# A GELU that is applied twice, and a weight split that moves from ScalarE and GpSimd to VectorE

## The chip, the cores and the metric

The kernel runs on the 8 cores of one Trainium2 chip. Each core takes 4 of the 32 sequences of the batch and all weights, and no core waits for another. The metric is the time of the slowest core in microseconds (us). On a core, TensorE (PE) multiplies matrices into PSUM, VectorE (DVE), ScalarE (ACT) and GpSimd (POOL) work on elements, and SyncE (SP) starts the transfers from HBM.

## The reference

A decoder layer: causal self-attention, cross-attention to a context, and a mixture of experts with soft slots. Only the last part is touched. Its core, with E = 8 experts, S = 128 slots each, D = 256 and a hidden width HID = 1024:

```
logits = jnp.einsum('bnd,esd->bnes', xn, sn)
dispatch = jax.nn.softmax(logits, axis=1)
combine = jax.nn.softmax(logits.reshape(b, n, e * s), axis=-1)
slots = jnp.einsum('bnd,bnes->besd', xn, dispatch)
h = jnp.einsum('besd,edh->besh', slots, w1) + b1[None, :, None, :]
h = jax.nn.gelu(h, approximate=False)
eo = jnp.einsum('besh,ehd->besd', h, w2) + b2[None, :, None, :]
out = jnp.einsum('bmd,bnm->bnd', eo.reshape(b, e * s, DIM), combine)
```

## The kernel before

The program has two blocks. `attention_and_routing` is the first half of the span and is left as it is. `experts` is the second half: a loop over the 8 experts on every engine, each engine with its own instruction stream, tied together by counting semaphores. Its instructions stand in the order in which the code is written, engine by engine; nothing reorders them.

Matrix products are made from rounded operands in three passes. An fp32 tensor a is split into a_hi, which is a rounded to the type fp32r, and a_lo = a - a_hi; a product a b is then a_hi b_hi + a_lo b_hi + a_hi b_lo. So every operand has to be rounded by one instruction and subtracted by another before TensorE can use it.

For one expert e the work is:

- **Layer 1** (`layer_1`, L1539). h has 1024 hidden rows in 8 groups m of 128, by 512 slot columns (4 sequences of 128 slots). A group is six matmuls of 128x512 into one of three PSUM banks p_h[m % 3]. From m = 3 on, a group waits until ScalarE has read the bank's last contents.
- **GELU** (`gelu`, L1732). ScalarE reads the bank and writes h, fp32, 128x512, into one of two buffers of h. From the third group on it waits until VectorE has done with that buffer.
- **The split of h** (`split_h`, L1637 and L1639). VectorE rounds h into h_hi and subtracts to h_lo, 128x512 each, group by group.
- **The split of w2.** ScalarE rounds the expert's second weights (`round_w2`, L1736, 128x2048) between its GELUs of groups 1 and 2, and GpSimd subtracts (L1785, 128x2048). The split of the next expert's w1 is ScalarE's L1736 (w_hi) and VectorE's `leave_w1` (L1643), during layer 2.
- **Layer 2** (`layer_2`, L1554). Four groups, one for each sequence b, of 24 matmuls of 128x256. The first one takes up h group by group as the splits come in. VectorE adds the bias (`add_bias`, L1652) into eo, GpSimd splits eo (`split_eo`, L1778 and L1780), and a combine group (`combine_batch`, L1570) of three matmuls adds the sequence to the output through VectorE's `add_to_y` (L1656).
- **In between**, TensorE makes the next expert's logits (L1502), transposes its dispatch weights (L1510) and fills its slots (L1520). VectorE shifts the logits (`shift`, L1605 to L1615) and normalises (L1619 to L1623); ScalarE takes the exponentials (L1705, L1719) and rounds the slots (L1725). GELU and exponential need different tables, so ScalarE loads one twice per expert. GpSimd splits the combine weights (L1769, L1771) after the exponential.

TensorE's order for an expert is: logits of the next, layer 1 (with the combine group of the last sequence of the expert before behind group 0, in the last expert behind group 1), layer 2 of sequences 0 and 1, transposes, layer 2 of sequence 2, combine 0, the two slot fills, combine 1, layer 2 of sequence 3, combine 2. SP loads an expert's w1 and w2 into one raw buffer each as soon as the expert before has been split.

## Time and profile before

| | |
|---|---|
| time, median of 3 runs | 465.23 us (464.82 to 480.36) |
| the profiled execution's own time | 461.13 us |
| its span, slowest core (core 1) | 459.3 us |
| spans of all cores | 455.0 to 459.3 us |
| busy: PE, DVE, ACT, POOL | 399.7, 307.8, 203.3, 152.8 us |

The page of the profile gives the busy time of each engine, the costliest groups of instructions and, in its part 4, the chain of work that ended last, followed back from the last instruction. Further views of the trace give that chain in order of time, the instructions of one engine in a stretch of time, and the busy times and the granted clock of TensorE in given stretches. Matmuls overlap, so what a group of them costs is read from the chain or from the distance of starts, not from the sum of durations. The granted clock is given as a share of full speed, 2.4 GHz; the lower level is 1.2 GHz, a share of 0.5.

### The profile page before, as it was taken

To read this page: it belongs to the slowest core of one execution; us is meant where nothing else is said; L and a number is where in the kernel's file an instruction comes from. 1 tells how busy PE (TensorE), PEld (TensorE's weight loads), DVE (VectorE), ACT (ScalarE), POOL (GpSimd) and SP (SyncE) were. 2 spreads that over 40 slices of the span, in tenths; PEclk is the share of its full clock that TensorE was granted. 3 is DMA by queue.
4 is the path that set the end of the run, shared out by engine and by line. 5 is a ranking of instruction groups with operands and counts; after the bars stand their busy time and mean duration, and the time that the engine had idled before them with its cause. 6 is when DMAs were issued, how large, how long until landed. Compare 5 with 4: busy or idle time off the path is not lost.

```text
span 459.3 us, 7408 instructions; the slowest of 8 cores (455.0 to 459.3 us)
## 1 busy us (share of the span) xinstructions
PE 399.7 (87%) x2796; PEld 336.4 (73%) x2796; DVE 307.8 (67%) x573; ACT 203.3 (44%) x357; POOL 152.8 (33%) x151
## 2 busy tenths in 40 slices
PE   1878898968999999669799898998998989989985
PEld 0667787845767676447697896996987969969874
DVE  6656656566576773656867768658668588686664
ACT  3534535642344446415533624454435245445430
POOL 6740404072020000211354244514633545246430
PEclk9998989997899999959899899898998999989998
DMA  8822051121010000211220231132202211320001
GB/s 198 199 69 69 15 146 28 38 101 39 1 36 19 19 2 9 86 28 75 93 91 13 91 105 32 61 105 91 81 24 93 97 20 80 104 91 2 0 2 36
DMA packets 17415, 28.56 MB, mean 62 GB/s; under 512 B 10860, under 2 KB 13596, under 8 KB 15204
## 3 DMA queue, kind: packets, MB, share of 16 engines
q1 hardware_dynamic: 17380, 28.09, 20.6%
q8 instruction: 22, 0.36, 0.3%
q14 instruction: 13, 0.11, 0.1%
HBM read 24.40 MB, written 0.41 MB: 54 GB/s over the span
## 4 chain that ended last, share of the span: by engine, by line
PE 34%; DVE 13%; ACT 6%; issue 2%; ACTq 0%
PE ex_p_e L1554 20%; DVE ex_h_hi L1637 9%; PE ex_p_h L1539 6%; DVE ex_h_lo L1639 4%; ACT ex_h L1732 3%; ACT ex_w_hi L1736 2%; PE ex_p_c L1570 2%; PE ex_p_x L1520 2%; PE ex_p_l L1520 2%; PE ex_p_l L1502 2%; PE ex_p_l L1510 1%; DVE ex_y L1656 0%; DVE ex_slots_lo L1629 0%; ACT ex_slots_hi L1725 0%; PE ex_p_c L1564 0%
## 5 line engine op out<-in xcount | busy, mean ns | idle before, releaser
L1732 ACT ACTIVATE ex_h<-ex_p_h,b 128x512 f32<-128x512 f32 x64 | 43.4, 690 | 84.9 <-DVE ex_h_lo L1639 44.8
L1554 PE MATMUL ex_p_e<-ex_w_hi,ex_h_hi 128*128 128x256 f32 x256 | 74.9, 293 | 0.9 <-DVE ex_h_lo L1639 0.9
L1554 PE MATMUL ex_p_e<-ex_w_hi,ex_h_lo 128*128 128x256 f32 x256 | 73.9, 289 | 0.0
L1554 PE MATMUL ex_p_e<-ex_w_lo,ex_h_hi 128*128 128x256 f32 x256 | 73.7, 288 | 0.0
L1637 DVE CAST ex_h_hi<-ex_h 128x512 fp32r<-128x512 f32 x64 | 58.7, 917 | 16.5 <-ACT ex_h L1732 16.4
L1539 PE MATMUL ex_p_h<-ex_slots_hi,w_hi 128*128 128x512 f32 x128 | 53.0, 414 | 17.0 <-ACT ex_h L1732 17.0
L1785 POOL TENSOR_TENSOR ex_w_lo<-w_raw,ex_w_hi 128x2048 fp32r<-128x2048 f32 x8 | 37.1, 4634 | 47.9 <-ACT ex_w_hi L1736 47.9
L1539 PE MATMUL ex_p_h<-ex_slots_lo,w_hi 128*128 128x512 f32 x128 | 52.6, 411 | 0.0
L1539 PE MATMUL ex_p_h<-ex_slots_hi,w_lo 128*128 128x512 f32 x128 | 52.4, 409 | 0.0
L1554 PEld LDWEIGHTS ex_p_e<-ex_w_hi,ex_h_hi 128*128 128x128 f32 x256 | 50.9, 199 | 1.9 <-DVE ex_h_lo L1639 1.3
L1554 PEld LDWEIGHTS ex_p_e<-ex_w_hi,ex_h_lo 128*128 128x128 f32 x256 | 50.7, 198 | 0.6
L1554 PEld LDWEIGHTS ex_p_e<-ex_w_lo,ex_h_hi 128*128 128x128 f32 x256 | 50.5, 197 | 0.0
L1639 DVE TENSOR_TENSOR ex_h_lo<-ex_h,ex_h_hi 128x512 fp32r<-128x512 f32 x64 | 45.0, 704 | 2.2
L1539 PEld LDWEIGHTS ex_p_h<-ex_slots_hi,w_hi 128*128 128x128 f32 x128 | 24.7, 193 | 25.4 <-ACT ex_h L1732 20.5
L984 DVE TENSOR_REDUCE c_nmax<-p_s 100x1 f32<-100x361 f32 x64 | 32.8, 529 | 13.9 <-PE p_s L699 13.0
L1778 POOL CAST ex_eo_hi<-ex_eo 128x258 fp32r<-128x258 f32 x30 | 27.4, 912 | 33.1 <-DVE ex_eo L1652 32.7
L1221 ACT ACTIVATE eT<-p_e 120x400 f32<-120x400 f32 (+1 forms) x48 | 24.0, 505 | 32.1 <-PE p_e L715 32.0
L1652 DVE TENSOR_TENSOR ex_eo<-ex_p_e,b 128x256 f32<-128x256 f32 x32 | 13.6, 425 | 34.8 <-PE ex_p_e L1554 31.3
L1539 PEld LDWEIGHTS ex_p_h<-ex_slots_lo,w_hi 128*128 128x128 f32 x128 | 25.1, 196 | 6.1
L1539 PEld LDWEIGHTS ex_p_h<-ex_slots_hi,w_lo 128*128 128x128 f32 x128 | 24.9, 195 | 5.0
L699 PE MATMUL p_s<-c_kT,qm_hi 128*100 128x362 f32 x64 | 23.9, 393 | 4.0 <-DVE c_nmax L984 2.8
L715 PE MATMUL p_e<-qm_hi,c_kT 128*120 128x400 f32 (+1 forms) x48 | 24.3, 506 | 0.0
(275 smaller groups left out, 880.0 us busy)
## 6 DMA issues: line engine op xcount, KB each, us to landing
w_raw<-in_ffn_w_dram SPq DMA_DIRECT2D x16, 1024.0 KB, 5.8
shared<-in_ctx_t_dram SPq DMA_DIRECT2D x4, 362.0 KB, 4.0
b<-in_ffn_b_dram SPq DMA_DIRECT2D x8, 128.0 KB, 3.0
w_raw<-in_ffn_slots_dram SPq DMA_DIRECT2D x1, 1024.0 KB, 7.1
qm_hi<-s_q_hi SPq DMA_DIRECT2D x16, 50.0 KB, 2.0
qm_lo<-s_q_lo SPq DMA_DIRECT2D x16, 50.0 KB, 2.0
qm_hi<-c_q_hi SPq DMA_DIRECT2D x16, 50.0 KB, 2.0
qm_lo<-c_q_lo SPq DMA_DIRECT2D x16, 50.0 KB, 2.0
```

The lines of the kernel that those rows point to most:

```text
L699: pe.matmul(p_s[h % 2][0:S, 0:SCP], qm_hi[:, (B + b) % 3, t, a, :], c_kT[:, b, t, :], start=True, stop=True).then_inc(c_s_made, 1)
L715: mm = pe.matmul(to, c_kT[:, b, t, keys], q.rearrange("p a s -> p (a s)"), start=False, stop=n == 1)
L984: dve.tensor_reduce(c_nmax[:, t, a:a + 1], p_s[h % 2][0:S, 0:SC], X, ALU.max, negate=True).then_inc(c_max_ready, 1)
L1221: act.activation(eT[0:nk, u % ER].rearrange("k h q -> k (h q)"), p_e[u % 2][0:nk, 0:HP * S], ACT.Exp).then_inc(c_e_ready, 1)
L1520: mm = pe.matmul(to[:, b * P:(b + 1) * P], xn_tokens[:, b, c * P:(c + 1) * P], dispatchT[:, b, :], start=True, stop=True)
L1539: mm = pe.matmul(p_h[m % 3][:, 0:R], w[:, c, cols], a[:, c, :], start=n == 0, stop=n == 3 * DC - 1)
L1554: mm = pe.matmul(p_e[b % 2][:, 0:D], a[:, m, rows], w[:, m, :], start=m == 0 and n == 0, stop=m == HC - 1 and n == 2)
L1637: dve.tensor_copy(h_hi[:, m, :], h[:, m % 2, :]).then_inc(h_split, 1)
L1639: dve.tensor_tensor(h_lo[:, m, :], h[:, m % 2, :], h_hi[:, m, :].bitcast(F32), ALU.subtract).then_inc(h_split, 1)
L1732: act.activation(h[:, m % 2, :], p_h[m % 3][:, 0:R], ACT.Gelu, bias=b1[:, e, m:m + 1]).then_inc(h_ready, 1)
L1778: pool.tensor_copy(eo_hi[:, b, :], eo[:, b, :]).then_inc(eo_split, 1)
L1785: pool.tensor_tensor(w2_lo[:].rearrange("p a b -> p (a b)"), w2_raw[:].rearrange("p a b -> p (a b)"), w2_hi[:].rearrange("p a b -> p (a b) ...
```

## The change

ScalarE applies the GELU to each bank twice: once into h, fp32, as before, and once into h_hi, of the rounded type. VectorE's rounding of h is gone, and it only subtracts. h has three buffers. The split of w2, rounding and subtraction, is now two VectorE instructions ahead of the first group of h; ScalarE's and GpSimd's parts of it are gone. The semaphores count accordingly: h_ready counts two for each group, h_split one, and the wait for the end of the expert before (e_made), ahead of which h_hi must not be overwritten, now also stands in ScalarE's stream.

```
-        h = sb("h", [P, 2, R])
+        h = sb("h", [P, 3, R])
...
                 if m >= 3:
-                    pe.wait_ge(h_ready, HC * e + m - 2)
+                    pe.wait_ge(h_ready, 2 * (HC * e + m - 2))
...
                     if b == 0:
-                        pe.wait_ge(h_split, 2 * (HC * e + m) + 2)
+                        pe.wait_ge(h_split, HC * e + m + 1)
...
             def split_h(e, m):
-                dve.wait_ge(h_ready, HC * e + m + 1)
+                dve.wait_ge(h_ready, 2 * (HC * e + m) + 2)
                 if m == 0 and e:
                     dve.wait_ge(e_made, B * e)
-                dve.tensor_copy(h_hi[:, m, :], h[:, m % 2, :]).then_inc(h_split, 1)
-                dve.wait_ge(h_split, 2 * (HC * e + m) + 1)
-                dve.tensor_tensor(h_lo[:, m, :], h[:, m % 2, :], h_hi[:, m, :].bitcast(F32), ALU.subtract).then_inc(h_split, 1)
+                dve.tensor_tensor(h_lo[:, m, :], h[:, (HC * e + m) % 3, :], h_hi[:, m, :].bitcast(F32), ALU.subtract).then_inc(h_split, 1)
+
+            def split_w2(e):
+
+                dve.wait_ge(w2_in, 16 * (e + 1))
+                if e:
+                    dve.wait_ge(e_made, B * e)
+                flat = lambda t: t[:].rearrange("p a b -> p (a b)")
+                dve.tensor_copy(flat(w2_hi), flat(w2_raw)).then_inc(w2_split, 1)
+                dve.wait_ge(w2_split, e + 1)
+                dve.tensor_tensor(flat(w2_lo), flat(w2_raw), flat(w2_hi).bitcast(F32), ALU.subtract).then_inc(w2_lost, 1)
...
                 if more:
                     shift(e + 1)
+                split_w2(e)
                 for m in range(HC):
                     split_h(e, m)
...
             def gelu(e, m):
                 act.wait_ge(h_made, HC * e + m + 1)
-                if m >= 2 or e:
-                    act.wait_ge(h_split, 2 * (HC * e + m - 1))
-                act.activation(h[:, m % 2, :], p_h[m % 3][:, 0:R], ACT.Gelu, bias=b1[:, e, m:m + 1]).then_inc(h_ready, 1)
+                if m >= 3 or e:
+                    act.wait_ge(h_split, HC * e + m - 2)
+                if m == 0 and e:
+                    act.wait_ge(e_made, B * e)
+                act.activation(h[:, (HC * e + m) % 3, :], p_h[m % 3][:, 0:R], ACT.Gelu, bias=b1[:, e, m:m + 1]).then_inc(h_ready, 1)
+                act.activation(h_hi[:, m, :], p_h[m % 3][:, 0:R], ACT.Gelu, bias=b1[:, e, m:m + 1]).then_inc(h_ready, 1)
...
                 for m in range(HC):
                     gelu(e, m)
-                    if m == 1:
-                        round_w2(e)
...
             for e in range(E):
-                pool.wait_ge(w2_split, e + 1)
-                pool.tensor_tensor(w2_lo[:].rearrange("p a b -> p (a b)"), w2_raw[:].rearrange("p a b -> p (a b)"),
-                                   w2_hi[:].rearrange("p a b -> p (a b)").bitcast(F32), ALU.subtract).then_inc(w2_lost, 1)
```

VectorE's stream from the shift on, where layer 1 of an expert begins. Before, each group of h is a rounding and a subtraction:

```order
L1605 TENSOR_REDUCE over<-ex_p_l 128x4 [waits ex_l_made]
L1609 TENSOR_TENSOR shared<-ex_p_l,over 128x400 [waits ex_d_shifted,ex_dT_made]
L1615 TENSOR_TENSOR shared<-ex_p_l,ex_nmax_row 128x400 [waits ex_c_ready]
L1637 CAST ex_h_hi<-ex_h 128x512 [waits ex_e_made,ex_h_ready]
L1639 TENSOR_TENSOR ex_h_lo<-ex_h,ex_h_hi 128x512 [waits ex_h_split]
L1656 TENSOR_TENSOR ex_y<-ex_p_c,ex_y 100x258 [waits ex_c_made]
L1637 CAST ex_h_hi<-ex_h 128x512 [waits ex_h_ready]
L1639 TENSOR_TENSOR ex_h_lo<-ex_h,ex_h_hi 128x512 [waits ex_h_split]
```

The same place of VectorE's stream in the changed kernel:

```order
L1605 TENSOR_REDUCE over<-ex_p_l 128x4 [waits ex_l_made]
L1609 TENSOR_TENSOR shared<-ex_p_l,over 128x400 [waits ex_d_shifted,ex_dT_made]
L1615 TENSOR_TENSOR shared<-ex_p_l,ex_nmax_row 128x400 [waits ex_c_ready]
L1645 CAST ex_w_hi<-w_raw 128x2048 [waits ex_e_made,w2_in]
L1647 TENSOR_TENSOR ex_w_lo<-w_raw,ex_w_hi 128x2048 [waits ex_w2_split]
L1637 TENSOR_TENSOR ex_h_lo<-ex_h,ex_h_hi 128x512 [waits ex_e_made,ex_h_ready]
L1664 TENSOR_TENSOR ex_y<-ex_p_c,ex_y 100x258 [waits ex_c_made]
L1637 TENSOR_TENSOR ex_h_lo<-ex_h,ex_h_hi 128x512 [waits ex_h_ready] x7
L1660 TENSOR_TENSOR ex_eo<-ex_p_e,b 128x256 [waits ex_eo_split,b2_in,ex_e_made]
```

The two instructions on w2 stand between the shift and the first h_lo, and the roundings of h are gone.

ScalarE's stream from the table load for the GELU on, before; ex_w_hi is w2 rounded:

```order
L1732 ACT_TABLE_LOAD [waits ex_h_split]
L1732 ACTIVATE ex_h<-ex_p_h,b 128x512 [waits ex_h_made]
L1732 ACTIVATE ex_h<-ex_p_h,b 128x512 [waits ex_h_split,ex_h_made]
L1736 CAST ex_w_hi<-w_raw 128x2048 [waits w2_in,ex_e_made]
L1732 ACTIVATE ex_h<-ex_p_h,b 128x512 [waits ex_h_split,ex_h_made] x6
L1705 ACT_TABLE_LOAD
```

The same place of ScalarE's stream in the changed kernel:

```order
L1743 ACT_TABLE_LOAD [waits ex_e_made,ex_h_split]
L1743 ACTIVATE ex_h<-ex_p_h,b 128x512 [waits ex_h_made]
L1744 ACTIVATE ex_h_hi<-ex_p_h,b 128x512
L1743 ACTIVATE ex_h<-ex_p_h,b 128x512 [waits ex_h_split,ex_h_made]
L1744 ACTIVATE ex_h_hi<-ex_p_h,b 128x512
L1743 ACTIVATE ex_h<-ex_p_h,b 128x512 [waits ex_h_split,ex_h_made]
L1744 ACTIVATE ex_h_hi<-ex_p_h,b 128x512
```

Every GELU has a second one behind it, the rounding of w2 is gone, and the waits that the code has ahead of the first GELU stand at the table load.

## Rows read from the trace of the kernel before

**Rows 1.** Busy time by stretch (start:end, length, then each engine, clock, DMA share, GB/s)

```profile
210.56:242.04 31.48, 28.68 (x181) 26.18 (x180) 22.61 (x32) 14.39 (x17) 13.78 (x12) 0.95 0.18 67
242.04:366.57 124.53, 116.20 (x729) 105.14 (x729) 89.21 (x132) 57.59 (x68) 51.86 (x45) 0.95 0.21 72
366.57:396.83 30.26, 27.77 (x183) 25.03 (x183) 22.93 (x33) 14.41 (x17) 13.00 (x12) 1.00 0.22 75
396.83:426.89 30.06, 27.96 (x177) 25.11 (x177) 22.08 (x32) 14.40 (x17) 12.23 (x10) 0.94 0.12 40
426.89:449.69 22.80, 20.57 (x126) 17.82 (x125) 14.21 (x21) 9.03 (x11) 9.55 (x9) 1.00 0.00 1
```

**Rows 2.** The chain in order of time, experts 2 and 5 (start us, us, what)

```profile
273.17 1.41 PE ex_p_h L1539 x6
...
279.46 4.38 DVE ex_h_hi L1637
...
294.23 0.44 PE ex_p_l L1510 x4
...
297.51 0.36 PE ex_p_c L1570 x3
297.88 0.89 PE ex_p_x L1520 x8
...
300.02 2.81 PE ex_p_e L1554 x24
...
303.19 1.09 PE ex_p_l L1502 x6
...
390.05 0.36 PE ex_p_c L1570 x3
```

**Rows 3.** Instructions of VectorE in order of time, expert 2 (start us, us, instruction)

```profile
274.38 0.56 DVE L1615 TENSOR_TENSOR ex_lag_c<-ex_p_l,ex_nmax_row 128x400 f32<-128x400 f32 x1
...
284.47 0.42 DVE L1637 CAST ex_h_hi<-ex_h 128x512 fp32r<-128x512 f32 x1
284.93 0.69 DVE L1639 TENSOR_TENSOR ex_h_lo<-ex_h,ex_h_hi 128x512 fp32r<-128x512 f32 x1
...
294.60 2.28 DVE L1643 TENSOR_TENSOR w_lo<-w_raw,w_hi 128x2048 fp32r<-128x2048 f32 x1
```

**Rows 4.** Instructions of GpSimd in order of time, expert 2; idle time before in brackets

```profile
272.73 0.74 POOL L1780 TENSOR_TENSOR ex_eo_lo<-ex_eo,ex_eo_hi 128x258 fp32r<-128x258 f32 x1
278.92 4.63 POOL L1785 TENSOR_TENSOR ex_w_lo<-w_raw,ex_w_hi 128x2048 fp32r<-128x2048 f32 x1 [5.45 <-ACT ex_w_hi L1736]
```

**Rows 5.** Costliest groups of the page: count, busy us, mean ns, idle before

```profile
L1637 DVE CAST ex_h_hi<-ex_h 128x512 fp32r<-128x512 f32 x64 | 58.7, 917 | 16.5 <-ACT ex_h L1732 16.4
L1785 POOL TENSOR_TENSOR ex_w_lo<-w_raw,ex_w_hi 128x2048 fp32r<-128x2048 f32 x8 | 37.1, 4634 | 47.9 <-ACT ex_w_hi L1736 47.9
```

**Rows 6.** Busy time by stretch around the end of layer 1, expert 2

```profile
282.90:285.40 2.50, 0.42 (x3) 0.01 (x1) 2.43 (x4) 0.69 (x1) 0.65 (x1) 1.00 0.00 0
285.40:289.40 4.00, 4.00 (x15) 3.52 (x16) 3.86 (x9) 2.92 (x4) 0.00 (x0) 0.58 0.71 262
```

**Rows 7.** Instructions of ScalarE in order of time, expert 2

```profile
267.69 0.69 ACT L1725 ACTIVATE ex_slots_hi<-ex_p_x,gamma_col 128x512 fp32r<-128x512 f32 x1 [3.48 <-PE ex_p_x L1520]
...
274.60 0.69 ACT L1732 ACTIVATE ex_h<-ex_p_h,b 128x512 f32<-128x512 f32 x1 [4.03 <-PE ex_p_h L1539]
...
278.74 1.27 ACT L1732 ACTIVATE ex_h<-ex_p_h,b 128x512 f32<-128x512 f32 x2
...
288.55 1.28 ACT L1705 ACT_TABLE_LOAD   x1
```

**Rows 8.** DMA issues: count, KB each, median us from issue to landing

```profile
w_raw<-in_ffn_w_dram SPq DMA_DIRECT2D x16, 1024.0 KB, 5.8
```

**Rows 9.** Instructions of VectorE and GpSimd in order of time, expert 5

```profile
387.14 2.45 DVE L1643 TENSOR_TENSOR w_lo<-w_raw,w_hi 128x2048 fp32r<-128x2048 f32 x1
...
387.39 2.46 POOL L1778 CAST ex_eo_hi<-ex_eo 128x258 fp32r<-128x258 f32 x1
```

More of the change, by code:

```diff
@@ L1531, in layer_1 @@
                 if m >= 3:
-                    pe.wait_ge(h_ready, HC * e + m - 2)
+                    pe.wait_ge(h_ready, 2 * (HC * e + m - 2))
                 elif e:
-                    pe.wait_ge(h_ready, HC * (e - 1) + M3[m])
+                    pe.wait_ge(h_ready, 2 * (HC * (e - 1) + M3[m]))
                 cols = slice(m * P, (m + 1) * P)
@@ L1736, in round_w @@
                 act.copy(hi.rearrange("p a b -> p (a b)"), raw[:].rearrange("p a b -> p (a b)")).then_inc(split, 1)
-            def round_w2(e):
-                if e:
-                    act.wait_ge(e_made, B * e)
-                round_w(e, w2_raw, w2_hi[:], w2_in, w2_split)
             round_slots(0, 0)
```

## The prediction

> **What bounds the kernel now.** The change touches only the experts' stage, the second half of the span, so I read the busy times by stretch for it first. From the first matmul of expert 0's layer 1 each expert takes about 31 us: 31.48 for expert 0, 124.53 for experts 1 to 4, 30.26 and 30.06 for experts 5 and 6, and 22.80 for expert 7 up to the end of its third layer-2 group [rows 1]. TensorE is busy for over 90% of it, so what counts is how much of a period TensorE itself needs.
>
> The chain in order of time gives that, piece by piece. Six matmuls of one layer-1 group take 1.41 us, the 24 of one layer-2 group 2.81, the four transposes 0.44, one combine group 0.36, each of the two slot fills 0.89, the next expert's logits 1.09 [rows 2]. With eight layer-1 groups, four layer-2 groups and four combine groups this is 11.28 + 11.24 + 0.44 + 1.44 + 1.78 + 1.09 = 27.27 us. The period has almost 4 us more, and the same chain shows where: VectorE's rounding of h takes 4.38 us at 279.46 [rows 2].
>
> That rounding is a 0.42 us instruction [rows 3]. It starts at 279.46, inside GpSimd's subtraction for w2_lo (278.92, 4.63 us, to 283.55), and ends with it, at 283.84 [rows 2, 4]. Every expert has this pair: the 58.7 us of the 64 roundings are 56 of 0.42 and eight of 4.38, as many as GpSimd's long subtractions [rows 5]. The long subtraction holds up VectorE's work on SBUF. TensorE then has no free bank of p_h. In the 2.50 us from 282.90 it is busy for 0.42, and when it goes on its granted clock is 0.58 of full speed over 4.00 us, so for most of them at the lower level of 1.2 GHz, where it was 1.00 (2.4 GHz) in the stall [rows 6]. So the stall costs idle time and then slow matmuls. In expert 5 the clock stayed at 1.00 [rows 1], yet its period is 3 us over 27.27, as h_lo came late for layer 2; the late VectorE is the root in either case.
>
> **The change part by part.** I count from t = 0 at the first layer-1 group of an expert (273.17 in expert 2 [rows 2]).
>
> GpSimd loses 4.63 us per expert. What follows there, the split of combine, waits for ScalarE's exponential anyway, so GpSimd itself gains no time on the path. What goes is the hold on VectorE: 4.38 - 0.42 = 3.96 us per expert.
>
> VectorE loses eight roundings of 0.42 and gets a rounding and a subtraction of 128x2048. The subtraction is the form of leave_w1, 2.28 us [rows 3]. A wide rounding on VectorE is in no row: from below it can't be under the 0.42 of a quarter of its width, from above 2.28, since a subtraction reads one operand more; I take 4 x 0.42 = 1.68, as it is the same operation. They stand behind the shift, which ends at 274.94, t = 1.77 [rows 3], so the split ends at 1.77 + 1.68 + 2.28 + 0.07 = 5.8 and h_lo of group 0 (0.69) at 6.5. (By the Trainium skill's page "VectorE: DVE Perf Modes", the section on the perf-mode tier table, an fp32 copy of 2048 elements from SBUF takes 1.23 us; by that, an estimate, the split would end at 5.35 and the sum would be the same.)
>
> ScalarE loses the 128x2048 rounding and applies the GELU twice. Two GELUs in a row take 1.27 us, the second 0.58 behind the first; with the rounded type written, one 128x512 instruction takes 0.69 as well [rows 7]. From above the pair costs 2 x 0.69 + 0.02 = 1.40, from below 1.27; I take 1.27, the row of just that. Either is no more than TensorE's 1.41 per group.
>
> Now the waits. Pair 0 runs from t = 1.43 (274.60 [rows 7]) to 2.70, pairs 1 and 2 behind their groups at 3.20 and 4.61; they need no split as h now has three buffers. Pair 3 wants group 3 (6.00) and h_lo 0 (6.5), and ends at 7.8. TensorE needs bank 0 back for group 6 at 0.36 + 6 x 1.41 = 8.82: 1.0 us to spare, and 0.4 with the wide rounding at its upper bound. Behind h_lo 0 stands add_to_y (0.43), then h_lo 1 by 7.55 and h_lo 2 by 8.2; pairs 4 to 6 follow each other to 11.65, pair 7 runs from 11.67 to 12.94, h_lo 7 ends at 13.65. Layer 2's first group wants it with its last three matmuls, at 11.64 + 7/8 x 2.81 = 14.10. So 0.45 to spare; with pairs of 1.40 it is 0.1 too late, 0.8 us over eight experts. On these rows the whole stall goes.
>
> Edits at no cost. ScalarE's table load (1.28 us [rows 7]) now also waits for the end of the last expert's layer 2; combine, logits and layer-1 group 0 cover it (0.36 + 1.09 + 1.41 = 2.86, in expert 7 without logits 1.77), without cover it would cost 1.28 per expert. The load of the next w2 is released by the split, at t = 5.8 in place of about 10.4; it takes 5.8 us [rows 8] and is wanted at 27.27 + 1.77, with the loads ahead of it on SP's queue unchanged. For expert 0 the first w2 comes in long before.
>
> What is late next. The exponentials and with them GpSimd's split of combine and eo come 0.58 us later against TensorE, behind the second GELU, while TensorE is faster. Expert 5, the period without slow clock, shows what this meets: leave_w1 runs from 387.14 to 389.59, and a rounding of eo of sequence 1, issued at 387.39, takes 2.46 and ends 0.26 behind it, at 389.85 [rows 9]. There eo of sequence 0 had just been done. Half a microsecond later its subtraction (0.74 [rows 4]) falls behind leave_w1 instead and, held in the same way, ends some 0.6 behind it, at about 390.2; TensorE takes up that sequence at 390.05 [rows 2]. I take 0.15 us for seven experts, 1.0 in all; from below 0, from above, with both halves of the split behind leave_w1, 389.85 + 0.74 + 0.1 = 390.7, so 0.65 x 7 = 4.6.
>
> The sum: expert 0, which has no combine of an expert before, 31.48 - 26.91 = 4.57; experts 1 to 4 124.53 - 109.08 = 15.45; expert 5 2.99; expert 6, without logits, 30.06 - 26.18 = 3.88; expert 7 22.80 - (11.28 + 0.36 + 8.43) = 2.73. That is 29.6, less 1.0: 28.6 us. The profiled execution took 461.13 us for a span of 459.3, so it would take 432.5. The median of the runs shown is 465.23, 4.1 above the profiled one; against it the forecast is 436.5 us.
>
> **The rivals.** First, part of the stall stays: the wide rounding runs as long as the blocked one does now (4.38 for 1.68), as something else holds it. That uses the 1.0 us to spare and costs 1.7 per expert, some 14 us: 450. For it speaks that any work of GpSimd at t = 1.8 to 5.8 would do this; against it that GpSimd's last work ahead ends at 273.47 (t = 0.3) [rows 4] and then waits for ScalarE until after layer 1.
>
> Second, the gain is given back in whole: the work stays on the two engines that hold each other up, and VectorE is occupied for 3.96 us by the split where it was held for 3.96. If the place within the period did not matter, only the eight roundings, 8 x (0.42 - 0.07) = 2.8 us in a chain that no longer bounds, would be won, and with a stall of some 3 us per expert left the time would be about 458. The Trainium skill's page "Perfetto Trace Analysis", section "Optimizing Scalar/DVE Operations", speaks for this: it says that GpSimd and VectorE share a read port, so that moving work between them might not help. By that rule alone the forecast is 458. The trace speaks against: VectorE is free at the new place, waiting for pairs 0 to 2, and was wanted at the old one.
>
> Third, slower: the split, now ahead of all h_lo, stands in their way. Break-even is at a split of 3.96 + 1.0 + 3.7 = 8.7 us. Were both of its instructions held for 4.38 us, as the rounding of h now is, it would take 1.68 + 2.28 + 8.76 = 12.7 and the time would be 465 + 8 x 4 = 497. Only a GpSimd operation of that length could do it, and the long one is gone.
>
> **How the numbers follow.** Forecast 0.75 (its own range 431 to 442: the absolute time from the profiled one or the median, the eo wait between 0 and 4.6); stall left in part 0.12; given back in whole 0.05; slower 0.04; more gained than summed, below 430, 0.04. The range goes from 430 into the first rival, to 446. A difference under 2% can't be told from none here: faster than 455.9 is 0.91, within 2% 0.05, slower 0.04.
>
> **What would show it.** Right: VectorE's 128x2048 rounding under 2 us at t = 1.8 and no instruction of it near 4 us; two GELUs per group about 0.58 apart; experts' periods near 27.3 us with the granted clock near 1.00 throughout; TensorE's wait for ScalarE ahead of layer-1 groups gone. A wait of the combine group on GpSimd's eo split would show the term of 1.0 right. Wrong: a layer-1 wait on the second GELU, a layer-2 wait on h_lo 7, or a stretch of experts at 1.2 GHz without a stall ahead of it.

## The result, and the profile after

The changed kernel takes 437.54 us (median of 4 runs, 434.04 to 438.99) against 465.02 us for the kernel before: a ratio of 0.9405, with a 95% interval of 0.933 to 0.9479. One of the four runs of the kernel before (480.36 us) was in a slower state that some executions of any kernel show, and the ratio leaves it out. The forecast was 436.5 us. The profiled execution took 436.64 us for a span of 434.8, on core 1; before it was 461.13 and 459.3.

The busy times on the page of the changed kernel, then the granted clock of TensorE in its 40 slices:

```profile
PE 389.4 (90%) x2796; PEld 329.9 (76%) x2796; DVE 278.4 (64%) x525; ACT 226.7 (52%) x413; POOL 118.1 (27%) x143
...
PEclk9898989998799999995899999999999999999899
```

GpSimd falls from 152.8 to 118.1 us, which is mostly the eight long subtractions (37.1 us); VectorE falls by 29 us, as it is no longer held eight times, while the 64 roundings of 0.42 that go and the eight splits of 1.22 + 2.29 that come nearly cancel; ScalarE rises by 23. That is an average over the whole kernel. The busy times by stretch tell what it is worth, with the same columns and stretches as [rows 1] (experts 1 to 5 in one, as they are alike):

```profile
211.64:238.56 26.92, 26.92 (x181) 24.70 (x180) 18.48 (x26) 17.32 (x24) 7.93 (x10) 1.00 0.23 79
238.56:375.13 136.57, 136.57 (x912) 125.60 (x911) 93.71 (x135) 87.14 (x120) 41.22 (x51) 1.00 0.25 83
375.13:401.37 26.24, 26.24 (x177) 24.05 (x177) 18.38 (x26) 16.32 (x24) 7.40 (x9) 1.00 0.13 46
401.37:425.13 23.76, 21.83 (x125) 18.91 (x125) 11.03 (x15) 12.96 (x19) 8.12 (x8) 0.93 0.00 1
...
404.20:406.08 1.88, 0.00 (x0) 0.03 (x1) 1.88 (x2) 1.25 (x2) 1.74 (x1) 1.00 0.00 0
406.08:410.00 3.92, 3.92 (x12) 3.21 (x13) 1.35 (x3) 0.92 (x2) 0.00 (x0) 0.58 0.01 2
```

Expert 0 takes 26.92 us (31.48 before), experts 1 to 5 take 136.57 / 5 = 27.31 each, expert 6 takes 26.24. In all of these TensorE is busy for the whole stretch, at a granted clock of 1.00. Expert 7 is the exception: 23.76, one microsecond *more* than the 22.80 of before. The last two rows lie inside it: TensorE is idle for 1.88 us, and then works for 3.92 us at a granted clock of 0.58.

The four savings are 31.48 - 26.92 = 4.56, then 124.53 + 30.26 - 136.57 = 18.22, then 30.06 - 26.24 = 3.82, and 22.80 - 23.76 = -0.96. Their sum is 25.64. The experts' stage began at 211.64 in this execution and at 210.56 in that of before, in a half of the program that the change does not touch; with these 1.08 us, and 0.06 at the end, the difference of 24.5 us between the two profiled executions is whole.

The chain in order of time for an expert in the middle has none of VectorE in layer 1 any more. The six-matmul pieces of [rows 2] stand together without a gap:

```profile
265.88 1.40 PE ex_p_h L1539 x6
...
267.63 9.79 PE ex_p_h L1539 x42
277.42 5.71 PE ex_p_e L1554 x48
```

VectorE at the same place, in order of time. The shift ends at 267.64, 1.76 us into layer 1, where [rows 3] had 1.77; the two instructions on w2 follow it, then the first subtraction of h, the last one of the expert, and the subtraction for the next w1:

```profile
267.08 0.56 DVE L1615 TENSOR_TENSOR ex_lag_c<-ex_p_l,ex_nmax_row 128x400 f32<-128x400 f32 x1
267.56 1.22 DVE L1645 CAST ex_w_hi<-w_raw 128x2048 fp32r<-128x2048 f32 x1
268.82 2.29 DVE L1647 TENSOR_TENSOR ex_w_lo<-w_raw,ex_w_hi 128x2048 fp32r<-128x2048 f32 x1
271.02 0.68 DVE L1637 TENSOR_TENSOR ex_h_lo<-ex_h,ex_h_hi 128x512 fp32r<-128x512 f32 x1
...
278.76 0.69 DVE L1637 TENSOR_TENSOR ex_h_lo<-ex_h,ex_h_hi 128x512 fp32r<-128x512 f32 x1 [0.71 <-ACT ex_h_hi L1744]
...
283.51 2.76 DVE L1651 TENSOR_TENSOR w_lo<-w_raw,w_hi 128x2048 fp32r<-128x2048 f32 x1
```

The wide rounding takes 1.22 us, the subtraction 2.29, and nothing on VectorE in these rows takes four microseconds. ScalarE in order of time shows the doubled GELU, the second 0.58 us behind the first:

```profile
267.31 0.69 ACT L1743 ACTIVATE ex_h<-ex_p_h,b 128x512 f32<-128x512 f32 x1 [1.50 <-PE ex_p_h L1539]
267.89 0.69 ACT L1744 ACTIVATE ex_h_hi<-ex_p_h,b 128x512 fp32r<-128x512 f32 x1
```

What goes wrong in expert 7 stands in the chain:

```profile
401.03 0.44 DVE ex_eo L1660
401.52 1.69 POOL ex_eo_hi L1783
403.29 2.66 POOL ex_eo_lo L1785
406.08 0.57 PE ex_p_c L1570 x3
406.65 9.94 PE ex_p_h L1539 x36
```

GpSimd splits eo of the last sequence of expert 6, which TensorE's combine group in expert 7 needs. This rounding takes 0.40 and this subtraction 0.74 where nothing holds them (the rows of the added wait, below, show both); here they take 1.69 and 2.66. VectorE in the same stretch:

```profile
401.73 1.22 DVE L1645 CAST ex_w_hi<-w_raw 128x2048 fp32r<-128x2048 f32 x1
402.98 2.37 DVE L1647 TENSOR_TENSOR ex_w_lo<-w_raw,ex_w_hi 128x2048 fp32r<-128x2048 f32 x1
```

Each GpSimd instruction ends a little behind the VectorE instruction that it overlaps: 403.21 against 402.95, and 405.95 against 405.35. Expert 7 has no logits behind it and so no shift ahead of the split. VectorE begins on w2 as soon as layer 2 of expert 6 is done, just when GpSimd needs to read SBUF, and TensorE waits, as its waits show:

```profile
PE ex_p_c L1570 <- POOL ex_eo_lo L1785: 1.9, 1, 1.9
```

It is the only wait of TensorE that the view lists from the start of the experts' stage to the end of this stretch (425.13), and it stands, with 1.9 us, in the traces of all eight cores.

### The profile page after: what moved, and what is told of

The parts are those of the page before. It is cut to its first block, busy times and chain, and to the rows that moved or that the text cites. A ratio compares the mean times of both kernels' runs of the same rounds, so it can differ in the third digit from the quotient of the medians.

```text
span 434.8 us, 7407 instructions; the slowest of 8 cores (429.9 to 434.8 us)
## 1 busy us (share of the span) xinstructions
PE 389.4 (90%) x2796; PEld 329.9 (76%) x2796; DVE 278.4 (64%) x525; ACT 226.7 (52%) x413; POOL 118.1 (27%) x143
## 4 chain that ended last, share of the span: by engine, by line
PE 50%; POOL 1%; DVE 1%; issue 0%; ACT 0%
PE ex_p_e L1554 21%; PE ex_p_h L1539 20%; PE ex_p_c L1570 2%; PE ex_p_x L1520 2%; PE ex_p_l L1520 2%; PE ex_p_l L1502 2%; PE ex_p_l L1510 1%; POOL ex_eo_lo L1785 1%; POOL ex_eo_hi L1783 0%; DVE ex_y L1664 0%; DVE ex_eo L1660 0%; DVE ex_slots_lo L1629 0%; ACT ex_slots_hi L1734 0%; PE ex_p_c L1564 0%; DVE x_all L1671 0%
## 5 line engine op out<-in xcount | busy, mean ns | idle before, releaser
L1554 PE MATMUL ex_p_e<-ex_w_hi,ex_h_hi 128*128 128x256 f32 x256 | 72.5, 283 | 0.0
L1554 PE MATMUL ex_p_e<-ex_w_hi,ex_h_lo 128*128 128x256 f32 x256 | 71.9, 281 | 0.0
L1554 PE MATMUL ex_p_e<-ex_w_lo,ex_h_hi 128*128 128x256 f32 x256 | 71.8, 281 | 0.0
L1637 DVE TENSOR_TENSOR ex_h_lo<-ex_h,ex_h_hi 128x512 fp32r<-128x512 f32 x64 | 43.5, 698 | 26.6 <-ACT ex_h_hi L1744 26.5
L1539 PE MATMUL ex_p_h<-ex_slots_hi,w_hi 128*128 128x512 f32 x128 | 51.0, 399 | 0.0
L1554 PEld LDWEIGHTS ex_p_e<-ex_w_hi,ex_h_lo 128*128 128x128 f32 x256 | 48.3, 188 | 0.4
L1554 PEld LDWEIGHTS ex_p_e<-ex_w_hi,ex_h_hi 128*128 128x128 f32 x256 | 48.3, 189 | 0.3
L1554 PEld LDWEIGHTS ex_p_e<-ex_w_lo,ex_h_hi 128*128 128x128 f32 x256 | 48.3, 188 | 0.0
L1744 ACT ACTIVATE ex_h_hi<-ex_p_h,b 128x512 fp32r<-128x512 f32 x64 | 43.6, 681 | 0.0
L1774 POOL CAST ex_combine_hi<-ex_combine 128x400 fp32r<-128x400 f32 x8 | 4.2, 519 | 118.4 <-ACT ex_combine L1728 118.4
L1783 POOL CAST ex_eo_hi<-ex_eo 128x258 fp32r<-128x258 f32 x30 | 27.6, 921 | 26.6 <-DVE ex_eo L1660 26.6
L1539 PEld LDWEIGHTS ex_p_h<-ex_slots_lo,w_hi 128*128 128x128 f32 x128 | 24.5, 191 | 5.9
L1539 PEld LDWEIGHTS ex_p_h<-ex_slots_hi,w_hi 128*128 128x128 f32 x128 | 24.5, 191 | 5.3
L1785 POOL TENSOR_TENSOR ex_eo_lo<-ex_eo,ex_eo_hi 128x258 fp32r<-128x258 f32 x30 | 24.0, 801 | 2.4
```

What stands on the lines that cost most here:

```text
L1539: mm = pe.matmul(p_h[m % 3][:, 0:R], w[:, c, cols], a[:, c, :], start=n == 0, stop=n == 3 * DC - 1)
L1554: mm = pe.matmul(p_e[b % 2][:, 0:D], a[:, m, rows], w[:, m, :], start=m == 0 and n == 0, stop=m == HC - 1 and n == 2)
L1637: dve.tensor_tensor(h_lo[:, m, :], h[:, (HC * e + m) % 3, :], h_hi[:, m, :].bitcast(F32), ALU.subtract).then_inc(h_split, 1)
L1744: act.activation(h_hi[:, m, :], p_h[m % 3][:, 0:R], ACT.Gelu, bias=b1[:, e, m:m + 1]).then_inc(h_ready, 1)
L1783: pool.tensor_copy(eo_hi[:, b, :], eo[:, b, :]).then_inc(eo_split, 1)
L1785: pool.tensor_tensor(eo_lo[:, b, :], eo[:, b, :], eo_hi[:, b, :].bitcast(F32), ALU.subtract).then_inc(eo_split, 1)
```

## The experiments

The theory is that one thing made the stall of before: GpSimd's 4.63 us subtraction held VectorE's work on SBUF at the end of layer 1. I call it the hold. Its rivals: that it was the *load* on VectorE (the eight roundings of h, which the doubled GELU takes away), that it was the *place* of the split in VectorE's stream, and that it was the third buffer of h. Each ratio below is to runs of the kernel before taken beside it, so ratios compare better across the rows than times do. The period of an expert, from the first layer-1 matmul of one expert to that of the next, for an expert in the middle:

| kernel | time, us | ratio to before, 95% | period, us |
|---|---|---|---|
| before | 461.8 to 465.0 | 1 | 31.1 |
| changed | 437.54 | 0.9405 [0.933, 0.9479] | 27.31 |
| changed, second time | 437.61 | 0.9469 [0.9431, 0.9507] | |
| GELU twice alone | 453.33 | 0.9794 [0.9743, 0.9845] | 29.86 |
| split of w2 on VectorE alone | 437.49 | 0.9462 [0.9416, 0.9508] | 27.66 |
| the same, at the old place | 443.08 | 0.9608 [0.9532, 0.9684] | 28.46 |
| changed, w2_lo back on GpSimd | 439.28 | 0.9502 [0.947, 0.9535] | 28.03 |
| changed, split at the old place | 434.87 | 0.9413 [0.9371, 0.9456] | 27.32 |
| changed, two buffers of h | 436.37 | 0.945 [0.9401, 0.9499] | 27.40 |
| changed, with a wait in expert 7 | 434.46 | 0.9387 [0.9355, 0.942] | |
| the same, second time | 432.91 | 0.9378 [0.9334, 0.9421] | |
| with the wait, w2_lo made twice | 445.40 | 0.9638 [0.9577, 0.9698] | 28.76 |

### The GELU alone

The GELU is applied twice and h has three buffers, as in the changed kernel; the split of w2 goes back to ScalarE and GpSimd.

```diff
-                split_w2(e)
...
+                    if m == 1:
+                        round_w2(e)
...
+                pool.wait_ge(w2_split, e + 1)
+                pool.tensor_tensor(w2_lo[:].rearrange("p a b -> p (a b)"), w2_raw[:].rearrange("p a b -> p (a b)"),
```

> One half of the change alone: the GELU is applied twice, VectorE only subtracts, h has three buffers, but w2 is rounded by ScalarE behind GELU group 1 and subtracted by GpSimd as before. The theory of the hold (GpSimd's long subtraction during layer 1 is the root): the hold of some 4 us stays, on h_lo of group 2 now; the third buffer and the missing roundings let layer 1 go on, but h_lo comes late for layer 2, by about 1.9 us per expert: 449 us, so about half of the gain. The rival theory of the load (VectorE simply had too much to do in layer 1, and the eight roundings of 0.42 us are what the change won): nearly the whole gain, 434 to 438. If the hold were all and the roundings and the buffer worth nothing, 465.

Measured: 453.33 us, 0.9794, some 4 us more than the 449 expected. The period is 29.86, of which TensorE is busy for 28.54:

```profile
273.18:303.04 29.86, 28.54 (x184) 25.28 (x183) 18.52 (x25) 18.68 (x25) 12.95 (x12) 1.00 0.23 76
```

VectorE's row shows three subtractions of h, 0.69 us each when alone, in 5.24:

```profile
280.63 5.24 DVE L1637 TENSOR_TENSOR ex_h_lo<-ex_h,ex_h_hi 128x512 fp32r<-128x512 f32 x3 [2.27 <-ACT ex_h_hi L1733]
```

and GpSimd's row shows what they stand against:

```profile
279.51 4.61 POOL L1786 TENSOR_TENSOR ex_w_lo<-w_raw,ex_w_hi 128x2048 fp32r<-128x2048 f32 x1 [6.03 <-ACT ex_w_hi L1737]
```

In the chain the first of the three is a piece of its own:

```profile
280.63 4.05 DVE ex_h_lo L1637
```

It ends at 284.68, 0.56 us behind GpSimd's, at 284.12. Without any rounding of h on VectorE two thirds of the stall stay, so that load is not its cause. What is held is now a subtraction, which reads two operands from SBUF; before it was a rounding, which reads one. The Trainium skill's page "SBUF — State Buffer", section "Who interferes with whom", says that VectorE and GpSimd share a pair of ports as an exclusive lock, and that whoever comes first keeps it for a whole instruction. The rows agree that one of the two waits, in this direction and, in expert 7, in the other one. On the order they agree here, where GpSimd's instruction starts at 279.51 and VectorE's at 280.63; in expert 7 GpSimd's rounding starts at 401.52 by its row, 0.21 us ahead of VectorE's at 401.73, and is still the one that is held, so the order of the recorded starts does not settle it there.

The remaining stall of 29.86 - 27.31 = 2.55 us per expert was larger than the 1.9 that I had expected, so this half is worth about a third of the gain. Of the 2.55 us 0.13 + 0.58 - 0.36 = 0.35 are in layer 2, where the first combine group waits 0.13 us for GpSimd's split of eo and takes 0.58. Of the other 2.2 most is the hold's, as ScalarE stands idle for 1.85 us, until the held work frees a buffer, ahead of its GELU of group 5. But ScalarE has the doubled GELU and the rounding of w2 in this kernel, and that rounding (1.91 us from 277.53) stands in the chain ahead of the held piece; no run separates its share.

### The split of w2 alone

The split goes to VectorE ahead of the first group, as in the changed kernel; ScalarE applies the GELU once, VectorE rounds and subtracts h, and h has two buffers, all as before.

```diff
-        h = sb("h", [P, 3, R])
+        h = sb("h", [P, 2, R])
...
-                dve.tensor_tensor(h_lo[:, m, :], h[:, (HC * e + m) % 3, :], h_hi[:, m, :].bitcast(F32), ALU.subtract).then_inc(h_split, 1)
+                dve.tensor_copy(h_hi[:, m, :], h[:, m % 2, :]).then_inc(h_split, 1)
+                dve.wait_ge(h_split, 2 * (HC * e + m) + 1)
+                dve.tensor_tensor(h_lo[:, m, :], h[:, m % 2, :], h_hi[:, m, :].bitcast(F32), ALU.subtract).then_inc(h_split, 1)
...
-                act.activation(h_hi[:, m, :], p_h[m % 3][:, 0:R], ACT.Gelu, bias=b1[:, e, m:m + 1]).then_inc(h_ready, 1)
```

> The other half alone: VectorE splits w2 ahead of the first group of h, GpSimd and ScalarE no longer do, but the GELU is applied once, VectorE rounds and subtracts h, and h has two buffers. The theory of the hold: with the split done at 5.3 us of layer 1 and 1.06 us per group, h_lo of group 7 ends at about 14.3 us, where TensorE wants it at 14.1, so 0.2 us per expert are lost and the new wait at the start of expert 7 stays: 438 to 441, nearly the whole gain. The rival theory of the load: VectorE now has 3.5 us more in layer 1 than before and no less elsewhere, so the time stays at 455 to 465.

Measured: 437.49 us, 0.9462, which is the time of the whole change. One period:

```profile
263.67:291.33 27.66, 27.62 (x183) 25.03 (x183) 22.04 (x35) 12.81 (x16) 8.38 (x11) 1.00 0.28 81
```

VectorE is busy for 22.04 us of 27.66 here, 3.3 more than in the changed kernel (93.71 / 5 = 18.74), and TensorE waits for 0.04. So the load theory falls from this side too: with all eight roundings left on VectorE nearly the whole gain is there. By the periods of the two traces the doubled GELU adds 27.66 - 27.31 = 0.35 us per expert to it; the ratios (0.9462 against 0.9405 and 0.9469) do not tell the two kernels apart.

### One instruction back on GpSimd

Only the subtraction of w2 goes back, the rest is the changed kernel.

```diff
-                dve.wait_ge(w2_split, e + 1)
-                dve.tensor_tensor(flat(w2_lo), flat(w2_raw), flat(w2_hi).bitcast(F32), ALU.subtract).then_inc(w2_lost, 1)
...
+                pool.wait_ge(w2_split, e + 1)
+                pool.tensor_tensor(w2_lo[:].rearrange("p a b -> p (a b)"), w2_raw[:].rearrange("p a b -> p (a b)"),
```

> The changed kernel with one instruction put back: the subtraction for w2_lo is GpSimd's again (4.63 us), behind VectorE's rounding of w2 ahead of the first group. The theory of the hold: VectorE's first h_lo, issued at about 3 us of layer 1, is held until GpSimd ends at 7.7 (a row of about 5 us in place of 0.69), the fourth GELU pair comes late by 0.8 us for its bank and h_lo of group 7 by 0.35: 1.2 us per expert or more, if the clock falls, 443 to 450. The rival, that GpSimd and VectorE run side by side and only VectorE's own load counted: VectorE has 2.3 us less to do, no h_lo above 0.8 us, 434 to 437.

Measured: 439.28 us, 0.9502, with a period of 28.03, so less than the hold was to cost. GpSimd's row:

```profile
270.99 5.03 POOL L1788 TENSOR_TENSOR ex_w_lo<-w_raw,ex_w_hi 128x2048 fp32r<-128x2048 f32 x1 [2.69 <-DVE ex_w_hi L1645]
```

VectorE's, three subtractions of h in 5.27:

```profile
270.83 0.69 DVE L1637 TENSOR_TENSOR ex_h_lo<-ex_h,ex_h_hi 128x512 fp32r<-128x512 f32 x1
...
272.50 5.27 DVE L1637 TENSOR_TENSOR ex_h_lo<-ex_h,ex_h_hi 128x512 fp32r<-128x512 f32 x3 [0.65 <-ACT ex_h_hi L1742]
```

The hold is there again, but the period is only 0.7 us longer than in the changed kernel, and nearly half of that is elsewhere: the first combine group waits for eo_lo.

```profile
288.94 0.12 issue
289.05 0.57 PE ex_p_c L1570 x3
```

That is 0.33 us over the 0.36 of an undisturbed group and leaves about 0.4 for the hold of h_lo. The nearest kernel to compare with is that of the GELU alone, which has the same three buffers, no rounding of h on VectorE and a hold of the same length, and loses 2.2 in the same way. Counted from the first layer-1 matmul (268.01 here), GpSimd's instruction ends at 8.0 us; there it ended at 284.12 - 273.18 = 10.9. Here the first subtraction of h got in ahead of it, and the second came late by less than the banks of p_h and the buffers allow. So a hold of the same length can be dear or nearly free depending on what is wanted while it lasts. How much of the difference is the earlier end, and how much is that ScalarE no longer rounds w2, no run separates. My expectation of 443 to 450 counted the length of the hold and not its end, and so was too high.

### The place of the split

In the changed kernel the split goes behind group 1, where the kernel before had the rounding of w2:

```diff
-                split_w2(e)
                 for m in range(HC):
...
+                    if m == 1:
+                        split_w2(e)
```

> The changed kernel with VectorE's split of w2 where ScalarE and GpSimd had it, behind group 1 of h, in place of ahead of group 0. The theory of the hold (GpSimd's operation was the trouble, and VectorE has the time in either place): the split runs from 5.2 to 8.7 us of layer 1, h_lo of group 2 comes at 9.4, with three buffers of h no bank is late and h_lo of group 7 ends at 13.7, where 14.1 is wanted; GpSimd's split of eo is done long before, so the wait in expert 7 goes as well: 3.7 us less than the changed kernel, equal to the kernel with the added wait. The rival theory of the place (the work has to stand where VectorE is free, ahead of the first group): VectorE is occupied for 3.5 us at the old spot as it was held for 4.0 there, most of the stall of 3.7 us per expert comes back, 455 to 460 on the scale of 465 for the kernel before.

Measured: 434.87 us, 0.9413. The period is as in the changed kernel:

```profile
266.83:294.15 27.32, 27.32 (x184) 25.12 (x183) 18.92 (x27) 17.22 (x24) 8.23 (x11) 1.00 0.26 83
```

With the GELU applied twice the split may stand at either place. In expert 7 the old place is even the better one, because it has two groups of h ahead of it: in the profiled execution GpSimd's split of eo takes its 0.40 and 0.74 us there and TensorE does not wait. The place alone is tried on the kernel with only the w2 half, whose `split_w2` moves from ahead of the loop to behind group 1 (shown against the kernel before):

```diff
                 for m in range(HC):
                     split_h(e, m)
...
+                    if m == 1:
+                        split_w2(e)
```

> The kernel before with one edit: the split of w2 is VectorE's, both instructions, at the place where ScalarE and GpSimd had it, behind group 1 of h; the GELU is applied once, VectorE rounds and subtracts h, h has two buffers. The theory of the hold: VectorE is occupied there for 3.5 us in place of being held for 4.0, but from 5.1 us of layer 1 on in place of 6.3, so the groups behind it start at 8.6 in place of 10.7; bank and h_lo of group 7 come 0.7 to 0.9 us late per expert, and the wait in expert 7 does not arise: 6 to 7 us over the best kernel, 441, a ratio of 0.950 to 0.957. The rival theory of the place: 0.98 to 1.0.

Measured: 443.08 us, 0.9608, a little over what I expected. With two buffers and the roundings of h on VectorE the place does matter: the period is 28.46 against 27.66, and TensorE waits twice in each of the eight experts, as the list of its waits shows (us in all, times, longest):

```profile
PE ex_p_e L1554 <- DVE ex_h_lo L1639: 3.3, 8, 0.4
PE ex_p_h L1539 <- ACT ex_h L1744: 2.2, 8, 0.3
```

So taking the hold away, with the GELU, the buffers and the place of the split as before, brings 31.13 - 28.46 = 2.67 of the 3.82 us per expert. One more thing goes in this kernel, as in the other ones with the w2 half: ScalarE's rounding of w2. No run takes the hold away and leaves that rounding. ScalarE's rows in the kernel before speak against it as the root:

```profile
276.94 1.90 ACT L1736 CAST ex_w_hi<-w_raw 128x2048 fp32r<-128x2048 f32 x1
...
284.65 0.69 ACT L1732 ACTIVATE ex_h<-ex_p_h,b 128x512 f32<-128x512 f32 x1 [4.64 <-DVE ex_h_lo L1639]
```

Behind the rounding ScalarE makes the GELUs of groups 2 and 3 by 280.01 [rows 7] and then stands idle for 4.64 us, until VectorE's held work is done. The rest of the 3.82 us comes with the place ahead of the first group (27.66) or with the doubled GELU (27.32 at the old place); with one of them, the other adds little. The place theory is right for one kernel and wrong for the other.

### Two buffers of h

```diff
-        h = sb("h", [P, 3, R])
+        h = sb("h", [P, 2, R])
...
-                if m >= 3 or e:
-                    act.wait_ge(h_split, HC * e + m - 2)
+                if m >= 2 or e:
+                    act.wait_ge(h_split, HC * e + m - 1)
```

> The changed kernel with two buffers of h, as before, in place of three. By the sum of the waits: GELU pair 2 has to wait for h_lo of group 0, 5.8 us into layer 1 in place of 4.6, ends at 7.1, and every later pair is on time: no difference to the changed kernel, within 1 us. The rival, that the third buffer carries the gain: a wait of TensorE on ScalarE's GELU in layer 1 of each expert, 8 us or more.

Measured: 436.37 us, 0.945, no difference from the changed kernel that can be told. One period is 27.40, TensorE busy throughout:

```profile
267.35:294.75 27.40, 27.40 (x183) 24.96 (x183) 18.98 (x27) 16.92 (x24) 8.22 (x11) 1.00 0.23 83
```

The third buffer is not what made the kernel faster.

### A wait in expert 7

In the last expert alone, VectorE waits ahead of the split until GpSimd has split eo of the expert before:

```diff
                     dve.wait_ge(e_made, B * e)
+                if e == E - 1:
+                    dve.wait_ge(eo_split, 2 * B * e)
```

> The changed kernel, with one more wait: in the last expert VectorE starts the split of w2 only when GpSimd has split eo of the expert before. The theory of the hold: in expert 7 no logits and no shift stand ahead of the split, so VectorE's two instructions on w2 hold up GpSimd's split of eo (1.68 and 2.65 us in place of 0.40 and 0.74), TensorE waits 1.93 us for it at the combine group and then runs 3.92 us at a clock of 0.58. Then the wait of 1.93 us goes, expert 7 takes 20.1 us up to the end of its third layer-2 group in place of 23.76, and the median falls by 3.7 us to about 434. The rival, that GpSimd is late there by itself or that the later split delays h_lo and moves the wait to layer 1 (h_lo of group 0 would come 1.3 us later, at about 5.7 us into layer 1 with the bank wanted at 8.8): no change, 437 to 438.

Measured: 434.46 us, 0.9387. The change of one wait is close to the spread of a kernel's runs, so it was run once more, beside the changed kernel on one chip:

> The changed kernel itself, beside the kernels it is compared with on one chip. Both theories: as before, a ratio of 0.94 to the kernel before, with the wait of 1.9 us at the combine group in expert 7 and 23.8 us for that expert up to the end of its third layer-2 group.

> The changed kernel with the split of w2 in the last expert behind GpSimd's split of eo, again, on the same chip as the changed kernel. The theory of the hold: 3.7 us less than the changed kernel, the wait of 1.93 us and the slow clock behind it. The rival: no difference that can be told.

Measured: 437.61 us without the wait, 432.91 with it; the intervals of the ratios, 0.9431 to 0.9507 and 0.9334 to 0.9421, do not overlap. The execution without the wait has the two held instructions in expert 7 again, 1.69 and 2.67 us, and TensorE's wait of 1.9 us behind them on all eight cores; in both executions with it no core has that wait. With it, expert 7 takes 20.10 us up to the end of its third layer-2 group, at a granted clock of 1.00:

```profile
404.97:425.07 20.10, 20.10 (x126) 17.90 (x125) 10.43 (x15) 13.00 (x19) 4.92 (x8) 1.00 0.01 1
```

GpSimd's rounding and subtraction of eo take 0.40 and 0.74 us:

```profile
405.14 0.40 POOL L1785 CAST ex_eo_hi<-ex_eo 128x258 fp32r<-128x258 f32 x1 [3.77 <-DVE ex_eo L1662]
405.62 0.74 POOL L1787 TENSOR_TENSOR ex_eo_lo<-ex_eo,ex_eo_hi 128x258 fp32r<-128x258 f32 x1
```

and VectorE stands idle for 1.05 us before it begins on w2, which costs TensorE nothing:

```profile
406.49 1.23 DVE L1647 CAST ex_w_hi<-w_raw 128x2048 fp32r<-128x2048 f32 x1 [1.05 <-POOL ex_eo_lo L1787]
```

The kernel with the wait is the faster one. By the traces the wait is worth 23.76 - 20.10 = 3.66 us, of which 1.9 are the idle time and the rest the slow clock behind it. TensorE's wait for GpSimd was mended by letting VectorE start later.

### How much room the split has

In the kernel with the wait, the subtraction of w2 is made twice, to the same result, so the split is 2.29 us longer.

```diff
                dve.tensor_copy(flat(w2_hi), flat(w2_raw)).then_inc(w2_split, 1)
-                dve.wait_ge(w2_split, e + 1)
+                dve.wait_ge(w2_split, 2 * e + 1)
+                dve.tensor_tensor(flat(w2_lo), flat(w2_raw), flat(w2_hi).bitcast(F32), ALU.subtract).then_inc(w2_split, 1)
+                dve.wait_ge(w2_split, 2 * e + 2)
                 dve.tensor_tensor(flat(w2_lo), flat(w2_raw), flat(w2_hi).bitcast(F32), ALU.subtract).then_inc(w2_lost, 1)
```

> The kernel with the added wait, and VectorE's subtraction for w2_lo done twice in every expert: 2.25 us more on VectorE ahead of the first h_lo. By the sum of the waits, h_lo of group 0 then ends at 8.3 us of layer 1 in place of 6.0 and GELU pair 3 at 9.6, where the bank is wanted at 8.8: the time to spare is used up and 0.8 us per expert are lost in layer 1, some 0.5 more where layer 2 wants h_lo of group 7, 1.0 to 1.4 per expert: 8 to 11 us more than the kernel with the added wait, a ratio of 0.955 to 0.965 to the kernel before. The rival, that VectorE has far more time to spare than that sum has it: no difference, 0.938 to 0.942.

Measured: 445.40 us, 0.9638, within the expected ratio. One period, in which TensorE is idle for about 1 us:

```profile
267.59:296.35 28.76, 27.78 (x183) 25.03 (x183) 20.71 (x29) 17.00 (x25) 8.28 (x10) 1.00 0.23 78
```

The waits of TensorE over the experts show where:

```profile
PE ex_p_h L1539 <- ACT ex_h_hi L1748: 5.9, 7, 1.1
PE ex_p_c L1570 <- POOL ex_eo_lo L1789: 0.5, 3, 0.2
```

It is the wait for a bank behind the GELU of group 3. The row of ScalarE that ends it names the subtraction of h that came late:

```profile
276.94 0.69 ACT L1747 ACTIVATE ex_h<-ex_p_h,b 128x512 f32<-128x512 f32 x1 [2.40 <-DVE ex_h_lo L1637]
```

The period is 28.76 - 27.31 = 1.45 us longer. Of these 1.1 lie in layer 1: from the first matmul of group 1 to that of layer 2 it takes 281.16 - 270.27 = 10.89 us, where the chain of the changed kernel has 9.79. Layer 2 of sequences 0 and 1 loses nothing to speak of, where I had expected some 0.5. The rest, 0.14 + 0.57 - 0.36 = 0.35, is at the first combine group, which comes behind a held eo_lo:

```profile
287.46 2.86 POOL ex_eo_lo L1789
290.32 0.14 issue
290.46 0.57 PE ex_p_c L1570 x3
```

So of the 2.29 us more of the split about 2.29 - 1.1 = 1.2 were covered: that much the split had to spare in the changed kernel. It does stand in the way of h_lo, as the slower rival had it, but only once it is longer than that.

## Why the prediction came out as it did

**The bound and the root.** "The long subtraction holds up VectorE's work on SBUF" was borne out: the kernel with only the w2 half has 0.9462, or 0.9608 with the split at the old place, where of the old work ahead of the stall only ScalarE's rounding of w2 is gone beside the hold; and the kernel with only the GELU half, which leaves the hold, has 0.9794 and a VectorE instruction of 4.05 us.

**The floor of a period.** 27.27 us was put together from pieces of the chain; 27.31 was measured. Experts 0 and 6 came to 26.92 and 26.24 against 26.91 and 26.18. The sum for experts 0 to 6, 26.9 us, came to 26.6.

**The split and its room.** The wide rounding was taken at 1.68 us, four times the narrow one, and takes 1.22; so h_lo 0 ended at 271.70 - 265.88 = 5.8 instead of 6.5. The sum does not change with it, since either is early enough. The room, "1.0 us to spare", is of the size of the 1.2 that the doubled subtraction gave, though with h_lo 0 earlier by 0.7 the same sum makes it 1.7. In that run 278.26 - 276.84 = 1.42 us pass from the end of h_lo 0 to TensorE's next matmul, where the prediction had 1.27 for the pair of GELUs; the rest of the difference stays open.

**The step that failed.** "They stand behind the shift" and "GpSimd's last work ahead ends at 273.47 (t = 0.3)" were read off expert 2 and taken for all eight. Expert 7 has no shift, so the split begins at 401.73, 0.21 us behind the start of GpSimd's rounding of eo. From there VectorE does to GpSimd what GpSimd had done to VectorE in [rows 4]. The prediction had this direction too, in [rows 9], where a long instruction of VectorE holds GpSimd's rounding of eo; it used that for the eo term and not here. The term of 2.73 us for expert 7 became a loss of 0.96, so 3.7 of the sum were wrong. With the wait its 20.07 came to 20.10. The prediction knew that expert 7 has no logits, and used it for the table load, but not for this.

**The eo term.** "What is late next" forecast a wait of 0.15 us in seven experts, 1.0 in all. It did not arise in this execution: eo_lo of sequence 0 started at 283.38, 0.13 us ahead of leave_w1, and it was leave_w1 that took 2.76 us in place of 2.29. In the run with w2_lo on GpSimd and in the one with w2_lo made twice the two start within 0.05 us of each other, eo_lo is the one that is held, for 2.84 to 2.90 us in each of the seven experts of the profiled core, and TensorE does wait for it: 0.12 and 0.14 us idle in the experts shown, 0.33 and 0.35 with the slower combine group behind it. So its mechanism is there and its size was taken too low, but a tenth of a microsecond decides who is held, and here it cost nothing.

**The absolute time.** 28.6 us were forecast; the profiled executions differ by 24.5. Of the forecast, 3.7 were too many for expert 7 and 0.3 for experts 0 to 6, the later start of the stage takes 1.1, and the 1.0 set aside for eo comes back: 28.6 - 3.7 - 0.3 - 1.1 + 1.0 = 24.5. The medians differ by 27.5, and that the predicted 436.5 is so near to 437.54 is in part luck. The profiled execution was forecast at 432.5 and took 436.64, so 4.1 more; but the 4.1 us by which the median of before lay above its profiled execution, which the forecast added again, came to 437.54 - 436.64 = 0.9.

**The rivals.** "Part of the stall stays" did not come, yet its sentence "any work of GpSimd at t = 1.8 to 5.8 would do this" is what expert 7 shows, only that there GpSimd's work is what is held. "Given back in whole" is refuted by 0.9405. The Trainium skill's page "Perfetto Trace Analysis", section "Optimizing Scalar/DVE Operations", warns that moving work between GpSimd and VectorE might not help, as they share a port; here the move of the split by itself, from GpSimd and ScalarE, took 5.4% off the time (0.9462), so for this move the measurement decides against the warning. By the rows two things go with that: VectorE does in 1.22 + 2.29 us what took GpSimd 4.6 for the subtraction alone, and does it where, in experts 0 to 6, TensorE waits for nothing. "Slower" had its break-even at a split of 8.7 us; at 1.22 + 2 x 2.29 = 5.8 us the kernel is still 3.6% faster than before.

What stays open: the 1.08 us by which the experts' stage began later in the profiled execution, differences of 2 us between executions of one kernel, and the share of ScalarE's rounding of w2 in what the move of the split won.

## What to carry to other kernels

Where GpSimd and VectorE both read SBUF, look in the trace for an instruction several times as long as its siblings of the same shape, and see whether it ends with a long one on the other engine; its length alone does not tell what such a hold costs: about 0.4 us here with an end at 8.0 us of layer 1, and up to 2.2 with an end at 10.9. Moving the long instruction to the engine that does it faster can be nearly the whole gain of a larger change. Redo such a reading for the first and the last pass of a loop, in which the work that kept two instructions apart may be missing; a wait that delays the instruction with time to spare is then worth more than it costs.

## What the runs showed of the hardware

- A VectorE subtraction, with both operands in SBUF, is held by GpSimd just as a rounding is: 4.05 us for 0.69. VectorE holds GpSimd in turn: 1.69 for 0.40 and 2.66 for 0.74 in expert 7, where the one held ends 0.26 and 0.60 us behind the other. The first of these two starts 0.21 us ahead of the VectorE instruction that holds it.
- VectorE's rounding of 128x2048 from SBUF takes 1.22 us where that of 128x512 takes 0.42, so four times the width costs 2.9 times the time.
- TensorE's granted clock was 0.58 over 3.92 us behind the 1.88 us in which it was idle, and 1.00 in the period shown of the kernel with w2_lo made twice, in which TensorE was idle for about 1 us.
